# TensorE's implied semaphore waits left out, and 61 transposes of the identity ahead of phase one's last ones

## The chip, the core and the metric

One core of a Trainium2 chip runs the kernel in one launch. The metric is the device time of one execution in microseconds; lower is better. PE is TensorE, DVE VectorE, ACT ScalarE, POOL GpSimd, SP SyncE.

## The reference

x is 2 x 1024 x 128, float32. Two blocks, each inside a residual, with a layer norm on either side:

```python
x = x + _layernorm(_L0_attn_ref(_layernorm(x), ...))   # gated linear attention, 16 heads of 8
x = x + _layernorm(_L0_ffn_ref(_layernorm(x), ...))    # 6 layers, each:
#   x = attn_layer(shift_tokens(x), ...) + x     16 heads of 64, windows of 32 that also see the window before
#   x = ffn_layer(shift_tokens(x), ...) + x      layer norm, a * gelu(gate), hidden size 341
```

An attention layer projects q, k and v (128 to 1024 each), scales q and k to length one, turns them by rotary tables, and lets each window of 32 tokens attend to itself and to the window before it.

## The kernel before

**Phase one** (`phase_one`) does the first block. Its end matters here. PE multiplies by Wout (L332), DVE takes the moments of the result, normalises, adds the residual and normalises again (L412), while PE has nothing to do. Then PE transposes the 16 normalised tiles (L338, each waits for its own tile), ACT copies them to XS, and phase two begins.

**Phase two** (`phase_two`) does the six layers. The unit is a tile: 128 tokens of one of the two sequences; a pair is the two tiles of one position. There are 8 pairs in a layer, 48 in all, 96 tiles. The loops are Python loops, so the program is a straight stream of instructions without branches. `run(step)` writes one step for each tile, as a software pipeline written out by hand: step a projects tile a, treats tile t = a.lag(3) (transposes of the heads, scores, probabilities, v projection) and tile o = a.lag(4) (values), and, in the first or second half of a pair, the parts of the feed-forward of earlier pairs f, g and w. Each engine has its own `step`, and the engines meet through semaphores alone.

PE's step, in order: k projection (`project`, two banks of 512 columns); first key turn (`turn_heads(t, 0, 0)`, four transposes); in a first half the first query turn (`turn_queries(0)`); q projection, first bank; in a second half the first query turn; in a first half the layer norm's transposes (`xm`); second key turn; in a first half the second query turn; q projection, second bank; in a second half the second query turn and the last part of W1; the masks (L1059); the scores (`scores`, L1071, 128 small matmuls); the v projection; then transposes of xn, or W2 (L1210); the values (`values`, L1108, 64 small matmuls); W1 in a first half (L1054); the transposes of the probabilities (L1040); Wo in a second half (L1221).

A projection of a tile takes three matmuls for each bank (L1025 to L1027: the high part of x by the high part of w, high by low, low by high), and in each layer's first two or three tiles, where the split weights are not ready, the whole float32 matmul of L1022 (`whole_weights`). A float32 matmul is two matmul instructions on PE, a transpose is one; each has a weight load before it. So a pair of tiles in the middle of a layer is 510 matmuls and 510 loads.

Waits: `pe.wait_ge(semaphore, value)` ahead of an instruction. The last wait of a group rides on the instruction itself; the others become semaphore instructions of their own on the same engine, of one or two waits each. They stand in the profile's views as EVENT_SEMAPHORE of the engine PEldq, with the line of a wait; L58 is the helper `wait`, and L1037 is in `weights_ready`. Semaphores that the text names: `x_split` (POOL has split the tokens), `k_squared`, `q_squared` (ACT has squared a bank), `k_turned`, `q_turned` (DVE has rotated), `k_hat`, `q_hat` (POOL has normalised a half of the heads, `normalise`, L930: first k, then q), `tk_out`, `tq_out` (ACT has copied turned heads), `v_out`, `v_shifted`, `pt_out`.

Of the kernel before, what the change touches and what calls it, by code (L numbers as in the profile page):

```python
# [21 lines left out]
P = 128  # L22
# [3 lines left out]
POS = LENGTH // P  # L26
# [22 lines left out]
RSQRT_SEED = 0x5F3759DF  # L49
SMALL_LOADED = 16 * (2 + 2 + 2 + 2 * NCH + 1)  # L50
X_READY = POS + TILES // 2
ROW_HALVES = ((0, 0), (64, 1))
# [72 lines left out]
def phase_one(nc, stack, new_sem, new_sb, bank, env):  # L125
# [76 lines left out]
    with nc.Block() as block:  # L202
# [60 lines left out]
        def _(pe):  # L263
# [64 lines left out]
            for j in range(NB):  # L328
                pe.wait_ge(mixed, j + 1)
                for i in range(4):  # L330
                    t = 4 * j + i
                    last = nc.tensor.matmul(bank(4 + j)[:, i * P:(i + 1) * P], xnT[:, t * P:(t + 1) * P],  # L332
                                            wout[:, :], start=True, stop=True)
                last.then_inc(y_done, 1)
            for j in range(NB):
                for i in range(4):
                    pe.wait_ge(x_normed, 4 * j + i + 1)
                    last = nc.tensor.transpose(bank(j)[:, i * P:(i + 1) * P], xn[:, 4 * j + i, :], ident[:, :])  # L338
                last.then_inc(x_turned, 1)
# [276 lines left out]
def phase_two(nc, stack, new_sem, new_sb, bank, env):  # L616
# [176 lines left out]
    with nc.Block() as block:  # L793
# [76 lines left out]
        INIT = 9  # L870
# [145 lines left out]
        def _(pe):  # L1016
# [11 lines left out]

            def weights_ready(a, n):
                if whole_weights(a, n):  # L1030
                    if n < 2:
                        pe.wait_ge(wkq_in, (a.layer + 1) * 32)
                    else:
                        pe.wait_ge(wv_in, (a.layer + 1) * 16)
                else:
                    for half in range(2):
                        pe.wait_ge(w_split[half], a.layer * (W_CHUNKS // 2) + n + 1)  # L1037
# [59 lines left out]
            def values(o, squared):  # L1097

                pe.wait_ge(pt_out, o.index * 2 + 2)
                for h2 in range(PAIRS):  # L1100
# [14 lines left out]
            def step(a):  # L1115
                t, o = a.lag(3), a.lag(4)
                w, f, g = a.back(2), a.back(3), a.back(3)
                first_half, second_half = a.seq == 0, a.seq == 1

                def turn_queries(j):  # L1120
                    pe.wait_ge(q_hat, t.index * 2 + 1 + j)
                    if j == 0:
                        wait(pe, pt_out, t.index * 2)
                    else:
                        pe.wait_ge(tq_out, t.index * 2 + 1)
                    turn_heads(t, 1, j).then_inc(tq_done, 1)

                if a.live:

                    if whole_weights(a, 0):  # L1130
                        pe.wait_ge(x_ready, x_parts(a))
                    else:
                        pe.wait_ge(x_split, splits(a))
                    weights_ready(a, 0)
                    wait(pe, k_squared, a.index * 2)
                    wait(pe, k_turned, a.index)
                    wait(pe, v_out, (a.index - 3) * 2)
                    for j in range(2):
                        project(a, j, j).then_inc(k_done, 1)
                if t.live:  # L1140
                    pe.wait_ge(k_hat, t.index * 2 + 1)
                    wait(pe, pt_out, t.index * 2 - 1)
# [4 lines left out]
                def project_q(j):  # L1147
                    wait(pe, o_out, o.index * 2 + j - 1)
                    if j == 0:
                        wait(pe, q_squared, a.index * 2)  # L1150
                        wait(pe, q_turned, a.index)
                        weights_ready(a, 1)
# [6 lines left out]
                if first_half and f.live:  # L1159

                    pe.wait_ge(xm_ready, f.pair + 1)
                    wait(pe, x_ready, f.pair + POS)
                    normed = a.back(1)
                    if normed.live:
                        pe.wait_ge(norm_ready, normed.pair + 1)
                    for b in range(2):
# [4 lines left out]
                if t.live:  # L1171
                    pe.wait_ge(k_hat, t.index * 2 + 2)
                    pe.wait_ge(tk_out, t.index * 2 + 1)
# [13 lines left out]
                if t.live:  # L1187
                    pe.wait_ge(tk_out, t.index * 2 + 2)
                    pe.wait_ge(init, INIT)
                    put_mask(t, 0)  # L1190
# [3 lines left out]
                if t.live:  # L1194
                    weights_ready(t, 2)
                    pe.wait_ge(k_squared, so_far(a.lag(-1)) * 2)
                    pe.wait_ge(k_turned, so_far(a.lag(-1)))
                    for half in range(2):
# [6 lines left out]
                if second_half and g.live:  # L1205
                    pe.wait_ge(w2_in, (g.layer + 1) * 32)
                    pe.wait_ge(u_ready, g.pair + 1)
                    pe.wait_ge(u_last_ready, g.pair + 1)
# [4 lines left out]
                if o.live:  # L1213

                    pe.wait_ge(v_shifted[o.seq], (o.pair + 1) * 16)
                    pe.wait_ge(q_turned, so_far(a.lag(-1)))
                    values(o, so_far(a.lag(-1)) * 2)
# [8 lines left out]
                if first_half and f.live:  # L1226
                    pe.wait_ge(w1_in, (f.layer + 1) * 16)
                    pe.wait_ge(xnT_ready, f.pair + 1)
# [11 lines left out]
                if second_half and w.live:  # L1240
                    pe.wait_ge(wo_in, (w.layer + 1) * 16)
                    pe.wait_ge(o_out, w.index * 2 + 4)
# [467 lines left out]
```

## Time and profile before

| | us |
|---|---|
| median of 3 runs | 1696.12 |
| lowest and highest | 1693.49 and 1696.28 |
| the profiled execution's own time | 1694.73 |
| its span, first to last instruction | 1692.9 |

The span is what the profile's views divide. Times in a view count from the start of the span. The mean granted clock of TensorE in it is 0.978 of 2.4 GHz. Matmuls are pipelined: their starts are measured, their ends are modelled, so neighbouring rows overlap. "issue" as the cause of idle time means that the profile shows nothing that the engine waited for.

### The profile page before, as it was taken

The numbers are of one execution on the slowest core, as the hardware profiler recorded it, in microseconds if no ns is written. First come the engines' busy times: TensorE is split into PE (matmuls) and PEld (weight loads), VectorE is DVE, ScalarE is ACT, GpSimd is POOL, SyncE is SP. The second block draws the span as 40 slices with busy tenths as digits, with TensorE's granted clock in tenths as the row PEclk, the third lists the DMA queues.
The fourth block names the chain that finished last, engine by engine and source line by source line (L and its number), as shares of the span: only waits on it lengthen the run. The fifth ranks groups of instructions, "written<-read, shape, count | busy, mean of one in ns | idle before, by whom it ended". The sixth has DMA issues, their size and how long they took to land.

```text
span 1692.9 us, 59960 instructions
## 1 busy us (share of the span) xinstructions
PE 1581.3 (93%) x24668; PEld 1247.4 (74%) x24668; DVE 1533.0 (91%) x2860; ACT 1231.1 (73%) x2300; POOL 1484.2 (88%) x1591
## 2 busy tenths in 40 slices
PE   6864799999999999999999999999999999999985
PEld 2342577887788777788877888878888877888773
DVE  6997899999999999999999999999999999999954
ACT  4012577887878878878788788787887888878863
POOL 3955998999999999999999999999998999999932
PEclk9987799999999999999999999999999999999997
DMA  5000111211212111212111211111211111211111
GB/s 158 0 1 3 29 35 51 67 47 31 58 55 58 58 41 46 63 36 70 55 40 36 67 56 57 43 46 43 70 49 50 58 43 31 71 43 43 35 33 34
DMA packets 48206, 80.76 MB, mean 48 GB/s; under 512 B 13428, under 2 KB 32258, under 8 KB 47810
## 3 DMA queue, kind: packets, MB, share of 16 engines
q1 hardware_dynamic: 47938, 76.94, 16.0%
q8 instruction: 198, 3.24, 0.8%
q14 instruction: 70, 0.57, 0.1%
HBM read 25.80 MB, written 1.05 MB: 16 GB/s over the span
## 4 chain that ended last, share of the span: by engine, by line
PE 64%; POOL 20%; issue 4%; ACT 2%; DVE 1%; POOLq 0%; DVEq 0%; ACTq 0%
PE PS L1040 13%; PE PS L1108 9%; PE PS L1221 7%; PE PS L1071 6%; PE PS L1025 6%; PE PS L1054 6%; POOL kq L930 6%; PE PS L1027 5%; PE PS L1026 5%; POOL kq L894 4%; POOL kq L897 4%; POOL sqr L902 3%; PE PS L1210 3%; PE PS L1059 2%; PE PS L1022 1%
## 5 line engine op out<-in xcount | busy, mean ns | idle before, releaser
L930 POOL TENSOR_TENSOR kq<-kq,inv 128x512 f32<-128x512 f32 x384 | 395.0, 1050 | 12.6 <-DVE inv L1452 10.1
L894 POOL TENSOR_TENSOR kq<-kq,kq_sin 128x512 f32<-128x512 f32 x192 | 250.4, 1304 | 37.8 <-DVE kq_sin L1426 37.8
L1426 DVE TENSOR_TENSOR kq<-PS,turn_tab 128x1024 f32<-128x1024 f32 x192 | 233.7, 1217 | 31.1 <-issue 14.9
L902 POOL TENSOR_TENSOR sqr<-sqr 128x512 f32<-128x512 f32 x192 | 242.7, 1282 | 6.2 <-ACT sqr L1256 5.7
L897 POOL TENSOR_TENSOR kq<-kq,kq_sin 128x512 f32<-128x512 f32 x192 | 246.5, 1284 | 0.0
L1298 ACT ACTIVATE pT<-PS 64x512 f32<-64x512 f32 x384 | 227.4, 592 | 21.4 <-PE PS L1040 14.0
L1025 PE MATMUL PS<-w_hi,x_hi 128*128 128x512 f32 x492 | 228.4, 464 | 11.5 <-ACT sqr L1256 11.4
L1426 DVE TENSOR_TENSOR kq_sin<-PS,turn_tab 128x1024 f32<-128x1024 f32 x192 | 233.1, 1214 | 0.0
L1256 ACT ACTIVATE sqr<-PS 128x512 f32<-128x512 f32 x384 | 207.7, 599 | 25.0 <-DVE kq_sin L1426 24.9
L1040 PE MATMUL PS<-ident,kq 128*128 128x128 f32 x1536 | 213.6, 275 | 2.4 <-ACT pT L1298 1.0
L1040 PEld LDWEIGHTS PS<-ident,kq 128*128 128x128 f32 x1536 | 178.3, 141 | 48.5 <-issue 25.7
L1267 ACT ACTIVATE kT<-PS 128x512 f32<-128x512 f32 x192 | 115.6, 602 | 132.0 <-PE PS L1040 131.0
L1027 PE MATMUL PS<-w_hi,x_lo 128*128 128x512 f32 x492 | 195.8, 398 | 0.0
L1026 PE MATMUL PS<-w_lo,x_hi 128*128 128x512 f32 x492 | 194.4, 395 | 0.0
L1108 PE MATMUL PS<-pT,vs 128*64 128x64 f32 x3072 | 189.7, 225 | 0.2 <-issue 0.2
L1108 PE MATMUL PS<-pT,vn 128*64 128x64 f32 x3072 | 185.4, 222 | 0.2 <-issue 0.2
L1108 PEld LDWEIGHTS PS<-pT,vs 128*64 128x64 f32 x3072 | 159.6, 138 | 25.6 <-issue 25.6
L1221 PE MATMUL PS<-o_T,w_o 128*128 128x256 f32 x768 | 173.8, 379 | 0.8 <-ACT o_T L1261 0.8
L1071 PEld LDWEIGHTS PS<-kT,q_T 64*32 64x32 f32 x12288 | 129.6, 105 | 50.9 <-issue 50.9
L1071 PE MATMUL PS<-kT,q_T 64*32 64x64 f32 x12288 | 150.4, 225 | 13.3 <-issue 13.1
L1108 PEld LDWEIGHTS PS<-pT,vn 128*64 128x64 f32 x3072 | 160.3, 138 | 0.3 <-issue 0.3
L1221 PEld LDWEIGHTS PS<-o_T,w_o 128*128 128x128 f32 x768 | 142.0, 190 | 18.3 <-issue 0.9
(152 smaller groups left out, 3553.7 us busy)
## 6 DMA issues: line engine op xcount, KB each, us to landing
vs<-vn SPq DMA_DIRECT2D x96, 384.0 KB, 3.7
vs<-vn SPq DMA_DIRECT2D x94, 128.0 KB, 3.4
wkq<-in_Wqkv SPq DMA_DIRECT2D x12, 512.0 KB, 5.5
rope_in<-in_rope SPq DMA_DIRECT2D x48, 128.0 KB, 3.7
w_v<-in_Wqkv SPq DMA_DIRECT2D x6, 512.0 KB, 5.7
w_o<-in_Wo SPq DMA_DIRECT2D x6, 512.0 KB, 5.9
w<-in_W SPq DMA_DIRECT2D x6, 341.0 KB, 5.4
X<-in_x SPq DMA_DIRECT2D x2, 512.0 KB, 4.8
```

Source lines behind the costliest of these rows:

```text
L894: nc.gpsimd.tensor_tensor(whole[:, :, 0:HALF], whole[:, :, 0:HALF], sines[:, :, HALF:DH], ALU.add)
L897: nc.gpsimd.tensor_tensor(whole[:, :, HALF:DH], whole[:, :, HALF:DH], sines[:, :, 0:HALF], ALU.add).then_inc(done, 1)
L902: nc.gpsimd.tensor_tensor(part[:, :, 0:HALF], part[:, :, 0:HALF], part[:, :, HALF:DH], ALU.add).then_inc(done, 1)
L930: nc.gpsimd.tensor_tensor(part, part, by.unsqueeze(2).to_broadcast([P, 8, DH]), ALU.mult).then_inc(hat, 1)
L1025: nc.tensor.matmul(bank(b), hi, w_hi[:, columns], start=True, stop=False)
L1026: nc.tensor.matmul(bank(b), hi, w_lo[:, columns], start=False, stop=False)
L1027: return nc.tensor.matmul(bank(b), lo, w_hi[:, columns], start=False, stop=True)
L1040: return nc.tensor.transpose(dst, src, ident[:, :])
L1071: last = nc.tensor.matmul(bank(S_BANK + odd)[WIN * g:WIN * g + WIN, block_at * KEYS:(block_at + 1) * KEYS], qT[rows, h2, WIN * win:WIN * w ...
L1108: last = nc.tensor.matmul(out[:, :, parity, :], val[:, h * DH:(h + 1) * DH], pT[:, odd, i, h2 % 4, :, :], start=True, stop=True, skip_grou ...
L1221: last = nc.tensor.matmul(bank(WO_BANK)[:, 0:TWO], wo[:, h2, :], oT[:, h2, :, :].rearrange("p b t -> p (b t)"), start=(h2 == 0), stop=(h2 ...
L1426: return nc.vector.tensor_tensor(dst, src, wide(turn_tab[a.par][:, n, c, :]), ALU.mult)
```

## The change

It does two things, both on PE. In phase one it puts 61 transposes of the identity, into bank 0, ahead of L338; nothing waits for them and they wait for nothing. In phase two it leaves out waits that others imply: on `k_turned`, `q_turned`, `norm_ready`, `x_ready`, `u_ready`; on weights, `init`, `w1_in`, `w2_in` and `wo_in` but for the steps in which they are new; on `k_squared` and `q_squared` ahead of the projections once the pipeline is full; on `k_hat` and the first `q_hat` where x_split implies them (`halves_later`). The second key turn waits for the second `q_hat` instead of the second `k_hat`, and the wait on `pt_out` ahead of the values stays only where no probabilities are made in the step.

```diff
+WARM_UP = 61
...
                 last.then_inc(y_done, 1)
+            for _ in range(WARM_UP):
+                nc.tensor.transpose(bank(0)[:, 0:P], ident[:, :], ident[:, :])
             for j in range(NB):
                 for i in range(4):
                     pe.wait_ge(x_normed, 4 * j + i + 1)
...
             def weights_ready(a, n):
+
+                if a.index % (2 * POS) not in (0, (2, 3, 2)[n]):
+                    return
                 if whole_weights(a, n):
...
             def values(o, squared):
 
-                pe.wait_ge(pt_out, o.index * 2 + 2)
                 for h2 in range(PAIRS):
...
+                halves_later = a.live and a.lag(4).live and not whole_weights(a, 0)
+
                 def turn_queries(j):
-                    pe.wait_ge(q_hat, t.index * 2 + 1 + j)
                     if j == 0:
+                        if not halves_later:
+                            pe.wait_ge(q_hat, t.index * 2 + 1)
                         wait(pe, pt_out, t.index * 2)
...
                     weights_ready(a, 0)
-                    wait(pe, k_squared, a.index * 2)
-                    wait(pe, k_turned, a.index)
+                    if not a.lag(4).live:
+                        wait(pe, k_squared, a.index * 2)
                     wait(pe, v_out, (a.index - 3) * 2)
...
                 if t.live:
-                    pe.wait_ge(k_hat, t.index * 2 + 1)
+                    if not halves_later:
+                        pe.wait_ge(k_hat, t.index * 2 + 1)
                     wait(pe, pt_out, t.index * 2 - 1)
...
                     if j == 0:
-                        wait(pe, q_squared, a.index * 2)
-                        wait(pe, q_turned, a.index)
+                        if not a.lag(5).live:
+                            wait(pe, q_squared, a.index * 2)
                         weights_ready(a, 1)
...
                     pe.wait_ge(xm_ready, f.pair + 1)
-                    wait(pe, x_ready, f.pair + POS)
-                    normed = a.back(1)
-                    if normed.live:
-                        pe.wait_ge(norm_ready, normed.pair + 1)
...
                 if t.live:
-                    pe.wait_ge(k_hat, t.index * 2 + 2)
+                    pe.wait_ge(q_hat, t.index * 2 + 2)
                     pe.wait_ge(tk_out, t.index * 2 + 1)
...
                     pe.wait_ge(tk_out, t.index * 2 + 2)
-                    pe.wait_ge(init, INIT)
+                    if t.index == 0:
+                        pe.wait_ge(init, INIT)
...
                     weights_ready(t, 2)
                     pe.wait_ge(k_squared, so_far(a.lag(-1)) * 2)
-                    pe.wait_ge(k_turned, so_far(a.lag(-1)))
...
-                    pe.wait_ge(w2_in, (g.layer + 1) * 32)
-                    pe.wait_ge(u_ready, g.pair + 1)
+                    if g.pos == 0:
+                        pe.wait_ge(w2_in, (g.layer + 1) * 32)
                     pe.wait_ge(u_last_ready, g.pair + 1)
...
                     pe.wait_ge(v_shifted[o.seq], (o.pair + 1) * 16)
-                    pe.wait_ge(q_turned, so_far(a.lag(-1)))
+                    if not t.live:
+                        pe.wait_ge(pt_out, o.index * 2 + 2)
                     values(o, so_far(a.lag(-1)) * 2)
...
-                    pe.wait_ge(w1_in, (f.layer + 1) * 16)
+                    if f.pos == 0:
+                        pe.wait_ge(w1_in, (f.layer + 1) * 16)
...
-                    pe.wait_ge(wo_in, (w.layer + 1) * 16)
+                    if w.pos == 0:
+                        pe.wait_ge(wo_in, (w.layer + 1) * 16)
```

## Rows read from the trace of the kernel before

**Rows 1.** The page: busy time by engine, and the chain that ended last.
```profile
PE 1581.3 (93%) x24668; PEld 1247.4 (74%) x24668; DVE 1533.0 (91%) x2860; ACT 1231.1 (73%) x2300; POOL 1484.2 (88%) x1591
...
PE 64%; POOL 20%; issue 4%; ACT 2%; DVE 1%; POOLq 0%; DVEq 0%; ACTq 0%
```

**Rows 2.** Windows: stretch, length, busy (count) PE, PEld, DVE, ACT, POOL; clock, DMA.
```profile
214.56:431.19 216.63, 212.42 (x3556) 173.36 (x3555) 202.23 (x371) 172.73 (x326) 202.46 (x223) 1.00 0.17 48
431.19:678.03 246.84, 244.06 (x4068) 198.43 (x4067) 232.93 (x428) 199.61 (x375) 232.04 (x256) 1.00 0.18 51
678.03:924.02 245.99, 243.76 (x4067) 198.38 (x4066) 233.03 (x429) 199.23 (x375) 232.00 (x256) 1.00 0.18 52
924.02:1168.45 244.43, 243.42 (x4068) 198.22 (x4067) 232.76 (x427) 199.60 (x375) 232.30 (x257) 1.00 0.18 52
1168.45:1414.95 246.50, 244.20 (x4067) 198.54 (x4067) 232.61 (x428) 199.62 (x375) 231.86 (x255) 1.00 0.18 51
1414.95:1599.44 184.49, 182.35 (x3058) 150.03 (x3057) 174.14 (x321) 148.19 (x279) 173.95 (x195) 1.00 0.16 45
678.03:829.66 151.63, 151.19 (x2548) 124.66 (x2547) 145.28 (x268) 123.37 (x233) 144.79 (x163) 1.00 0.21 59
1323.33:1414.95 91.62, 91.62 (x1521) 73.46 (x1521) 87.43 (x161) 75.72 (x143) 87.24 (x94) 1.00 0.14 41
678.03:709.13 31.10, 30.76 (x507) 24.30 (x506) 30.22 (x56) 25.50 (x49) 30.17 (x34) 1.00 0.21 57
1076.63:1106.72 30.09, 30.07 (x512) 25.05 (x511) 28.74 (x54) 24.45 (x47) 28.58 (x33) 1.00 0.15 42
```

**Rows 3.** Timeline of PE, four tiles' scores: start, length, count [idle before <- cause].
```profile
308.40 1.12 PE L1071 MATMUL PS<-kT,q_T 64*32 64x64 f32 x90
...
553.04 1.43 PE L1071 MATMUL PS<-kT,q_T 64*32 64x64 f32 x122
554.76 0.31 PE L1071 MATMUL PS<-kT,q_T 64*32 64x64 f32 x6 [0.28 <-issue]
...
584.30 1.32 PE L1071 MATMUL PS<-kT,q_T 64*32 64x64 f32 x108
...
829.66 1.48 PE L1071 MATMUL PS<-kT,q_T 64*32 64x64 f32 x128
```

**Rows 4.** The page's DMA queues: transfers, MB, share of the 16 engines.
```profile
q8 instruction: 198, 3.24, 0.8%
```

**Rows 5.** Source view of L1125: semaphore instructions, duration least/median/most in ns.
```profile
L1125 PEldq EVENT_SEMAPHORE x96: 51/51/51, 180.9 to 1642.4; - x96
```

**Rows 6.** Timeline of PE in a second half, around the second query turn.
```profile
826.07 1.15 PE L1040 MATMUL PS<-ident,kq 128*128 128x128 f32 x8
...
827.29 0.39 PE L1026 MATMUL PS<-w_lo,x_hi 128*128 128x512 f32 x1
827.52 0.40 PE L1027 MATMUL PS<-w_hi,x_lo 128*128 128x512 f32 x1
827.80 0.63 PE L1040 MATMUL PS<-ident,kq 128*128 128x128 f32 x4
828.27 1.03 PE L1054 MATMUL PS<-xnT,w 128*85 128x256 f32 x4
```

**Rows 7.** Timeline of PE: the end of the values, and the v projection.
```profile
820.63 0.29 PE L1108 MATMUL PS<-pT,vn 128*64 128x64 f32 x4
820.85 0.70 PE L1054 MATMUL PS<-xnT,w 128*128 128x256 f32 x2
...
831.07 0.50 PE L1025 MATMUL PS<-w_hi,x_hi 128*128 128x512 f32 x1
```

**Rows 8.** Timeline of POOL: second half of `normalise`, first k, then q.
```profile
822.71 2.06 POOL L930 TENSOR_TENSOR kq<-kq,inv 128x512 f32<-128x512 f32 x2
```

**Rows 9.** Timeline of PE at the end of phase one.
```profile
139.52 4.34 PE L338 MATMUL PS<-ident,xn 128*128 128x128 f32 x16 [15.24 <-DVE xn L412]
```

**Rows 10.** Windows view, columns as in rows 2, ahead of L338.
```profile
132.80:139.50 6.70, 0.00 (x0) 0.00 (x0) 6.60 (x32) 0.00 (x0) 2.02 (x3) 0.50 0.00 0
```

## The prediction

> **What bounds the kernel now.** I first read the page's busy shares and its chain: PE is busy 93% of the span and holds 64% of the chain, so what PE is spared can reach the end [rows 1]. But a share is a mean; so I cut the steady part (214 to 1599 us) into layers with the windows view, from the first scores matmul of one layer to that of the next [rows 2]. The same work, 4067 or 4068 matmuls and as many loads, takes 246.84, 245.99, 244.43 and 246.50 us. In two stretches of [rows 2] PE is busy nearly all the time (151.19 of 151.63, 91.62 of 91.62); the first covers a layer's pairs 0 to 4 and the second its pairs 5 to 7, so together they are one clean layer: 243.25 us. DVE has 145.28 of the 151.63 us and POOL 144.79, so behind PE there are some 6.4 us in five pairs, 1.3 us per pair.
>
> What makes a layer longer than 243.25? I went down to PE's timeline around the scores (L1071, 128 matmuls of 64 columns, the fastest stream of instructions in the kernel). In an undisturbed tile they are one row, 1.48 us. In others the row is broken by a gap whose cause is "issue": the profile shows nothing that it waited for [rows 3]. It breaks after 122 matmuls at 553.04, after 108 one pair later (584.30), and after 90 at 308.40. The break walks back 14 matmuls per pair, so it is tied to a place in PE's instruction stream. The DMA section names it: queue q8 fetches instructions in 198 transfers, 3.24 MB, 16.4 KB each [rows 4]; 49336 loads and matmuls [rows 1] and some 1500 semaphore instructions over 198 transfers give 257 each, so a block of 256. A pair of tiles has 1020 loads and matmuls and, counted from the code, 32 semaphore instructions: 1052 = 4 x 256 + 28, and 28 instructions are the 14 matmuls. I read: the first instruction of a block comes late when most of the block before it was scores, which are used up faster than anything else. It happens only while the break stands after matmul 88 to 127 (31 of the 90 tiles in the six windows). From 678.03 to 829.66 the break goes from matmul 76 to 11, and nothing is lost [rows 2]. This takes part in the sum because PE is the bound: the pairs grow by what the gaps last.
>
> **The change, part by part.**
>
> *Fewer waits.* PE carries one wait on the load itself; the others go as semaphore instructions of 51 ns with up to two waits each [rows 5]; L1125, a second wait in each of 96 tiles, has its 96. So n waits cost (n-1)/2 of them, rounded up. Before, a step has 16: k projection 3, first key turn 1, first query turn 1, q projection 2, layer norm turn or W2 1, second key turn 1, second query turn 1, mask 1, v projection 2, values 2, W1 or Wo 1. After, 3 stay: k projection 1 (x_split, v_out), second key turn 1 (q_hat, tk_out), values 1 (v_shifted, q_squared). A pair falls from 1052 to 1026. With the extra waits of each layer's first steps a layer falls from 8384 instructions (32.75 blocks) to 8134 + 58 = 8192, which is 32 blocks exactly. So the break stops walking: it comes back to the same matmul in each layer.
>
> *Where it stops.* The 61 transposes are 61 loads and 61 matmuls, 122 instructions, ahead of all of phase two. At 308.40 the break stood after matmul 90; 97 semaphore instructions ahead of it go and 122 come, so the scores start 25 instructions later in the stream and the break comes about 12 matmuls earlier, after 77. At 553.04: 289 go, 122 come, the break moves 83 matmuls on, to 205, and less the 128 of a block that is 77 again. Over all steady tiles it lies between 70 and 82: inside the region where nothing was lost.
>
> *The sum.* Four whole layers: 983.76 - 4 x 243.25 = 10.8 us. Layer 1 from its second pair: 216.63 against 243.25 less a clean first pair of 31.10 = 212.15, 4.5 us. Layer 6, six pairs: 184.49 against 151.63 + 30.09 = 181.72, 2.8 us [rows 2]. Together 18.1 us, or 0.58 per broken tile. Two more broken tiles lie just outside and should mend too, 1.2 us; two in the last 70 us stay. Sum 19.3 us.
>
> *Semaphore time itself.* Most of these instructions run while the array has work queued, and cost nothing. At two seams I looked for a price. In second halves the second query turn starts 0.28 after the last projection matmul started, where projections follow each other by 0.23, and its four transposes take 0.47 to the next matmul where 0.44 is four by 0.11 [rows 6]: 0.08 us, 47 times, 3.8 us. This one goes, as tq_out alone now rides on the load. The v projection after the scores loses two. It starts 0.07 before the modelled end of the scores of [rows 3]; the W1 matmul after the values, whose semaphore instruction is long past, also starts 0.07 before the end of the values [rows 7]. So this seam is the array's own and I take 0; the bound is 2 x 51 ns in 94 tiles, 9.6 us more. A loss there I exclude: nothing is added. The second key turn keeps its instruction.
>
> *The moved wait.* The second key turn now waits for q_hat, not k_hat, 2. In second halves POOL ends that at 824.77 and PE comes to this turn at about 826.5, in the middle of the eight transposes from 826.07 [rows 6, 8]; 1.4 us is the least that I found over the tiles. Behind it on PE would stand the rest of the step; it does not bind. The other waits dropped are implied by waits that stay (a square follows its rotation, a split token follows POOL's normalising), so no stall is expected in their place.
>
> *The transposes.* PE is idle for 15.24 us before L338, which starts at 139.52 on DVE's xn [rows 9]. 61 by 0.11 us (the pace of [rows 6], at 2.4 GHz) are 6.7, by twice that at 1.2 GHz 13.4: both fit, cost 0. Do they gain? They end by 131 (138 at 1.2 GHz); from 132.80 to 139.50 the granted clock was 0.50 with PE idle [rows 10], and in the fast case PE is idle there again. So 0; the bounds are 0 and -2.2 us (half of the 4.34 us of L338 itself, if all of it hung on the clock).
>
> Total: 1694.7 (profiled execution; span 1692.9) - 19.3 - 3.8 = 1671.6. The median of the runs shown is 1696.12, 1.4 above the profiled one, so I give **1673**.
>
> **A rule against.** The rows put 0.58 us on a block that begins late in the scores. The Trainium skill, "Runtime: NRT & Kernel Launch", section "Instruction fetch mechanics", has the same blocks (16 KiB, 256 instructions) but says that crossing one costs a DMA tail-bump, "mostly hidden". By that rule the place of the crossing would be worth nothing, and only the 3.8 us would be left: 1691, or 1692 as a median. The trace agrees on the size of a block, not on the crossing being hidden inside the scores.
>
> **The rivals.**
> 1. *The break stops in the wrong place* (slower). Since a layer is exactly 32 blocks, what is decided once holds for all. If the 61 transposes counted 61 instructions and not 122 (a repeated load of the same identity left out), the break would stand after matmul 101 to 112 in all steady tiles, and 94 x 0.58 = 54.5 us would be paid where 19.3 is now: 1671.6 + 54.5 = 1726, median 1727. It decides from the point where the break passes matmul 88. Against it: every matmul in the trace has a load of its own, also where it repeats the one before [rows 1, 2].
> 2. *The gaps stay*, since they follow data transfers on the DMA rings and not the block's place: they vary from 0.1 to 1.2 us, which speaks for a part of that. Then 1692. Against it: 14 matmuls per pair.
> 3. *The semaphore time at the v seam was exposed after all*: 9.6 us more, 1663.
> 4. *DVE or POOL takes over* behind a faster PE. A clean pair of 30.09 has 28.74 of DVE [rows 2] and goes to 30.01, so DVE would have to lose 1.3 us first; if it took back a third of the gain, 1680.
>
> **Numbers.** The forecast 0.78, rival 1 0.07, rival 2 0.08, rival 3 0.06, rival 4 0.01. A measurement of this kernel can tell about 0.2%, 3.4 us. Faster: 0.78 + 0.06 + 0.01 and a quarter of rival 2, 0.87. Same: the rest of rival 2, 0.06. Slower: 0.07. The range 1664 to 1682 goes down nearly to rival 3 and up to the case in which half of the gaps stay (1673 + 9.6).
>
> **What would show it.** Right: layers of about 242.6 us, all alike; scores rows of x128 and 1.48 us; "PE PS L1071 <- issue" near 1 us in total; some 1140 semaphore instructions fewer; a 2.4 GHz stretch after 124 that ends before 139.5; L338 still at 139.5. Wrong: broken scores rows in steady tiles (rivals 1 and 2 by their number), L1025 after the scores starting earlier against their end (rival 3), PE waiting for POOL kq at the second key turn, or idle on DVE (rival 4).

## The result, and the profile after

| | before | changed |
|---|---|---|
| median, us (runs) | 1694.87 (4) | 1677.24 (4) |
| lowest and highest | 1693.49 and 1696.28 | 1676.85 and 1677.83 |
| profiled execution, its span | 1694.73, 1692.9 | 1677.83, 1676.0 |

The ratio is 0.9888, 95% interval [0.9876, 0.9900]: 17.6 us less by the medians, 16.9 by the profiled executions, where the sum of the prediction had 23.1. In the changed kernel lines are numbered a little higher: the scores are L1077, transposes L1046, projections L1028 to L1030, whole weights L1025, W1 L1060, masks L1065, values L1113, Wo L1227; L341 is what L338 was.

The page after: busy time, the fetch queue, the chain.

```profile
PE 1582.0 (94%) x24729; PEld 1252.5 (75%) x24729; DVE 1536.5 (92%) x2860; ACT 1229.9 (73%) x2300; POOL 1483.9 (89%) x1591
...
q8 instruction: 194, 3.18, 0.8%
...
PE 59%; POOL 24%; issue 4%; DVE 2%; ACT 2%; POOLq 0%; DVEq 0%; ACTq 0%
```

194 blocks where there were 198 [rows 4], and 61 matmuls more than in [rows 1]: the stream is as long as was counted. PE holds less of the chain and POOL more.

The windows after, cut from scores to scores as in [rows 2], same columns.

```profile
213.96:430.49 216.53, 211.99 (x3555) 173.75 (x3555) 206.56 (x375) 172.91 (x326) 202.00 (x223) 0.99 0.17 48
430.49:673.39 242.90, 242.30 (x4067) 198.05 (x4067) 232.70 (x428) 199.37 (x375) 231.99 (x256) 1.00 0.19 52
673.39:916.37 242.98, 242.38 (x4067) 198.06 (x4067) 232.78 (x428) 199.25 (x375) 231.92 (x256) 1.00 0.19 52
916.37:1159.35 242.98, 242.37 (x4067) 198.04 (x4067) 232.61 (x428) 199.36 (x375) 232.16 (x256) 1.00 0.19 52
1159.35:1402.28 242.93, 242.31 (x4068) 198.08 (x4067) 232.73 (x428) 199.36 (x375) 232.05 (x256) 1.00 0.19 52
1402.28:1583.72 181.44, 180.84 (x3057) 149.68 (x3057) 174.00 (x321) 148.06 (x279) 173.35 (x195) 1.00 0.16 46
```

The four whole layers are alike to 0.1 us and 12.0 us shorter together. The last stretch gives 3.05. But the first, from the third tile to the end of layer 1, gives 0.10 where the prediction had 4.5; that stretch needs explaining.

Timeline of PE: a row of scores that was cut at 553.04 before [rows 3], and the second query turn of a second half.

```profile
551.87 1.48 PE L1077 MATMUL PS<-kT,q_T 64*32 64x64 f32 x128
...
822.72 0.40 PE L1030 MATMUL PS<-w_hi,x_lo 128*128 128x512 f32 x1
822.96 0.62 PE L1046 MATMUL PS<-ident,kq 128*128 128x128 f32 x4
823.41 1.03 PE L1060 MATMUL PS<-xnT,w 128*85 128x256 f32 x4
```

95 of the 96 scores rows are whole (x128); only the last tile, at 1627.07, is cut, by 0.46 us. The turn starts 0.24 after the last projection matmul (0.28 before) and takes 0.45 to the next (0.47 before, [rows 6]): 0.06 us, and middle pairs take 30.03 where they took 30.09.

The start of phase two is where it went wrong. Timelines of DVE, then POOL, then PE in the changed kernel, in the same 14 us:

```profile
207.19 1.28 DVE L1492 COPY o_T<-PS 128x512 f32<-128x512 f32 x2
208.39 6.38 DVE L1570 TENSOR_TENSOR w_lo<-w_v,w_hi 128x512 fp32r<-128x512 f32 x1
214.69 1.21 DVE L1642 TENSOR_REDUCE ss<-sqr 128x32 f32<-128x1024 f32 x1
```
```profile
207.51 2.08 POOL L933 TENSOR_TENSOR kq<-kq,inv 128x512 f32<-128x512 f32 x2
209.52 1.32 POOL L897 TENSOR_TENSOR kq<-kq,kq_sin 128x512 f32<-128x512 f32 x1
210.77 1.30 POOL L900 TENSOR_TENSOR kq<-kq,kq_sin 128x512 f32<-128x512 f32 x1
212.00 0.22 POOL L965 TENSOR_TENSOR xm<-xm,first 128x2 f32<-128x2 f32 x1
212.15 2.07 POOL L933 TENSOR_TENSOR kq<-kq,inv 128x512 f32<-128x512 f32 x2
218.23 1.26 POOL L897 TENSOR_TENSOR kq<-kq,kq_sin 128x512 f32<-128x512 f32 x1 [4.02 <-DVE kq_sin L1434]
```
```profile
219.48 0.75 PE L1028 MATMUL PS<-w_hi,x_hi 128*128 128x512 f32 x1 [4.04 <-ACT sqr L1264]
```

One subtraction of VectorE (`rest_of_weights`, the low part of the value weights) takes 6.38 us; POOL works without a pause until 214.22 and only then does it end. In the kernel before, the same instruction took 1.45 us at 209.27, in the middle of a like run of POOL. Behind it ACT waits for DVE, PE for ACT, and POOL for DVE. The delay reaches PE through POOL's probabilities. Their eight transposes, first in the kernel before, then in the changed one:

```profile
221.62 1.09 PE L1040 MATMUL PS<-ident,pn 128*128 128x128 f32 x8 [1.40 <-POOL pn L988]
```
```profile
225.07 1.09 PE L1046 MATMUL PS<-ident,pn 128*128 128x128 f32 x8 [0.43 <-POOL pn L991]
```

The fifth tile's scores start at 248.74, 3.1 us later than before (245.68), though three cut rows ahead of it are whole now. From there to the 93rd tile the change gains 18.8 us, and behind it 1.2.

One more wait is new, at the first tile's second key turn, which now waits for the second `q_hat` (0.19 us of waiting at 180.47 before):

```profile
181.34 0.66 PE L1046 MATMUL PS<-ident,kq 128*128 128x128 f32 x4 [1.97 <-POOL kq L933]
```

The first scores follow at 185.30, where they started at 183.31. It costs nothing in the end: the third tile's scores start at 213.96, before at 214.56.

PE at the end of phase one (timeline), and the windows view of the idle stretch ahead of L341:

```profile
123.49 6.82 PE L337 MATMUL PS<-ident 128*128 128x128 f32 x61
139.08 4.49 PE L341 MATMUL PS<-ident,xn 128*128 128x128 f32 x16 [8.77 <-DVE xn L415]
```
```profile
134.17:139.08 4.91, 0.00 (x1) 0.00 (x1) 4.81 (x23) 0.00 (x0) 0.68 (x2) 0.50 0.00 0
```

The 61 transposes took 6.82 us inside the idle time, the clock was at half again for the last 4.9 us, and L341 was no shorter for them (4.34 before, [rows 9]).

### The profile page after: what moved, and what is told of

It reads as the page before. It is cut to its first block, busy times and chain, and to the rows that moved or that the text cites. A ratio compares the mean times of both kernels' runs of the same rounds, so it can differ in the third digit from the quotient of the medians.

```text
span 1676.0 us, 58941 instructions
## 1 busy us (share of the span) xinstructions
PE 1582.0 (94%) x24729; PEld 1252.5 (75%) x24729; DVE 1536.5 (92%) x2860; ACT 1229.9 (73%) x2300; POOL 1483.9 (89%) x1591
## 4 chain that ended last, share of the span: by engine, by line
PE 59%; POOL 24%; issue 4%; DVE 2%; ACT 2%; POOLq 0%; DVEq 0%; ACTq 0%
PE PS L1046 12%; PE PS L1113 8%; PE PS L1227 7%; POOL kq L933 7%; PE PS L1028 6%; PE PS L1060 6%; PE PS L1077 5%; PE PS L1030 5%; PE PS L1029 5%; POOL kq L897 5%; POOL kq L900 4%; POOL sqr L905 4%; PE PS L1215 3%; PE PS L1065 2%; POOL w_lo L914 1%
## 5 line engine op out<-in xcount | busy, mean ns | idle before, releaser
L933 POOL TENSOR_TENSOR kq<-kq,inv 128x512 f32<-128x512 f32 x384 | 396.3, 1056 | 11.8 <-DVE inv L1460 8.6
L1028 PE MATMUL PS<-w_hi,x_hi 128*128 128x512 f32 x492 | 228.8, 465 | 14.4 <-ACT sqr L1264 14.3
L1046 PE MATMUL PS<-ident,kq 128*128 128x128 f32 x1536 | 212.7, 275 | 4.3 <-POOL kq L933 2.6
L1046 PEld LDWEIGHTS PS<-ident,kq 128*128 128x128 f32 x1536 | 177.6, 141 | 47.7 <-issue 12.6
L1030 PE MATMUL PS<-w_hi,x_lo 128*128 128x512 f32 x492 | 196.0, 398 | 0.0
L1113 PE MATMUL PS<-pT,vs 128*64 128x64 f32 x3072 | 190.4, 226 | 0.1
L1113 PE MATMUL PS<-pT,vn 128*64 128x64 f32 x3072 | 186.3, 223 | 0.0
L1113 PEld LDWEIGHTS PS<-pT,vs 128*64 128x64 f32 x3072 | 162.5, 138 | 26.0 <-issue 26.0
L1227 PE MATMUL PS<-o_T,w_o 128*128 128x256 f32 x768 | 173.8, 379 | 0.7 <-ACT o_T L1269 0.7
L1113 PEld LDWEIGHTS PS<-pT,vn 128*64 128x64 f32 x3072 | 162.9, 139 | 0.0
L1227 PEld LDWEIGHTS PS<-o_T,w_o 128*128 128x128 f32 x768 | 142.2, 190 | 18.2 <-ACT o_T L1269 0.8
L1077 PEld LDWEIGHTS PS<-kT,q_T 64*32 64x32 f32 x12288 | 126.8, 105 | 33.5 <-issue 33.5
L1060 PE MATMUL PS<-xnT,w 128*128 128x256 f32 (+1 forms) x576 | 147.6, 393 | 3.7 <-ACT ge L1313 3.0
```

Source lines behind the costliest of these rows:

```text
L933: nc.gpsimd.tensor_tensor(part, part, by.unsqueeze(2).to_broadcast([P, 8, DH]), ALU.mult).then_inc(hat, 1)
L1028: nc.tensor.matmul(bank(b), hi, w_hi[:, columns], start=True, stop=False)
L1030: return nc.tensor.matmul(bank(b), lo, w_hi[:, columns], start=False, stop=True)
L1046: return nc.tensor.transpose(dst, src, ident[:, :])
L1060: return nc.tensor.matmul(bank(b)[0:m, columns], w1[:, part * HIDDEN + c0:part * HIDDEN + c0 + m], xnT[:, :], start=True, stop=True)
L1113: last = nc.tensor.matmul(out[:, :, parity, :], val[:, h * DH:(h + 1) * DH], pT[:, odd, i, h2 % 4, :, :], start=True, stop=True, skip_grou ...
```

## The experiments

What each left out or undid is in its diff. The middle columns are read from the trace of the profiled execution: scores rows that are over 0.07 us longer than a whole one (cut) with what they lose in sum, the start of the fifth tile's scores, and the time of VectorE's subtraction.

Some traces are of fast executions: with 30 transposes the trace is of the one of 1683.32, where the times go up to 1693.46; with 90, 1674.49 (up to 1677.12); with the transposes alone, 1690.29 (up to 1694.12); with 20, 1690.50 (1689.74 to 1700.34). So the rows cut in them may be fewer than in the median execution. The kernel before, timed beside the others, had medians of 1697.1 to 1698.7, and 1694.87 beside the change; kernels are compared by their ratios to it, or within the traces.

| kernel | median (or one time) | ratio, 95% | rows cut, us | fifth tile | subtraction |
|---|---|---|---|---|---|
| before | | | 35, 21.2 | 245.68 | 1.45 |
| changed, 61 | 1677.24 | 0.9888 [0.9876, 0.9900] | 1, 0.5 | 248.74 | 6.38 |
| no transposes | 1680.10 | 0.9896 [0.9875, 0.9918] | 1, 0.2 | 249.58 | 6.38 |
| 20 transposes | 1694.54 | 0.9986 [0.9968, 1.0004] | 25, 13.6 | 248.93 | 6.37 |
| 30 transposes | 1688.98 | 0.9954 [0.9933, 0.9975] | 13, 8.9 | 246.67 | 1.46 |
| 90 transposes | 1676.78 | 0.9873 [0.9858, 0.9888] | 0, 0 | 246.75 | 1.46 |
| transposes alone | 1693.34 | 0.9974 [0.9964, 0.9984] | 20, 12.4 | 248.71 | 6.36 |

### The place of the break

No transposes, and 30 of them, with the waits left out as in the change:

```diff
-WARM_UP = 61
+WARM_UP = 0
```

> The waits left out as in the change, without the 61 transposes. Counted from the code the break then stands 132 to 144 matmuls behind the start of the scores in all steady tiles, so it has moved out of the scores into the v projection. If the place of the break and the semaphore instructions are all that the change gives (my theory), the steady layers take 242.9 to 243.0 us each as with the transposes, no scores row is broken, and the total is 1672 to 1680; the spread is for what the first tiles of layer 1 do. If the transposes bring a gain of their own (a warmer PE at the start of phase two, or only a break inside matmuls 70 to 82 is harmless), the total is over 1680: up to 2.2 us more for the first, 54 us more for the second.

Measured 1680.1, on the upper edge (one of the four at 1675.64). The scores are whole, but the layers take 243.1 to 243.6 where the change has 242.9: 2.6 us between the fifth and the 93rd tile. Laid beside the kernel with 90 transposes, matmul by matmul, the lost time stands where a block begins: in 8 of the 12 blocks that begin in transposes, up to 0.56 us each, and in 6 of the 36 that begin in the values. The 88 breaks inside the scores, now after matmul 4 to 16, cost nothing. So a break outside the scores is not always free, as I had taken it to be, and in the traces the transposes are worth some 2.6 us, by the place that they give the breaks; the ratios of the two kernels overlap.

```diff
-WARM_UP = 61
+WARM_UP = 30
```

> The change with 30 transposes in place of 61: 62 instructions fewer, so the break stands 31 matmuls later, after matmul 102 to 114 in 92 of 96 tiles. Theory: each of these tiles pays the mean of 0.58 us that the kernel before shows for breaks there, 92 x 0.58 = 53 us; the total is 1730 (1715 to 1745), the layers some 9.3 us longer than 242.9 each, and nearly every scores row is cut. Rival (the gaps follow data transfers, or the semaphore instructions, and not the place): within 3 us of the changed kernel, 1674 to 1681.

Both theories missed: 1688.98, and in the trace (of the execution of 1683.32) 13 rows cut and not 92. Two cut rows, PE's timeline:

```profile
306.72 1.31 PE L1077 MATMUL PS<-kT,q_T 64*32 64x64 f32 x108
309.35 0.41 PE L1077 MATMUL PS<-kT,q_T 64*32 64x64 f32 x20 [1.32 <-issue]
...
582.04 1.30 PE L1077 MATMUL PS<-kT,q_T 64*32 64x64 f32 x107
583.54 0.42 PE L1077 MATMUL PS<-kT,q_T 64*32 64x64 f32 x21 [0.20 <-issue]
```

Where a row is cut, it is cut at the matmul that the count gave (102 to 114). But most are not cut. The single transfers of q8 in the trace show why. For every tile with the break behind matmul 88 I took the time from the start of the block's transfer to its first instruction on PE:

```
                     break after   tiles  cut  least..most when cut   median of all
before               88 to 127     38     34   2.21 .. 2.88 us        2.39
  of these           101 to 107     4      4   2.21 .. 2.39           2.35
30 transposes        101 to 107    51      0   -                      7.50
30 transposes        108 to 114    41     13   2.32 .. 2.73           2.94
changed, 61          71 to 83      92      0   -                      9.5
```

A block can be used 2.2 to 2.9 us after its transfer begins (of which the transfer is about 1 us). In the kernel before, the transfer began so late in nearly every such tile; at the same matmul, with the waits out, it began 7.5 us ahead in the middle tile. The blocks that begin late outside the scores fit: in the kernel without transposes the transfers of those 8 and 6 began 2.4 to 3.1 us ahead, those of the 88 in the scores 9.2 us or more. So two things set the price of a crossing: how fast the 256 instructions are used up, and how far ahead their successor was asked for. The prediction had only the first. Data transfers do not explain the late start: in the kernel before, ahead of the scores at 262.24, the trace has no transfer at all from 256 us until q8's own at 261.38.

The kernel before with the transposes alone:

```diff
+WARM_UP = 61
...
+            for _ in range(WARM_UP):
+                nc.tensor.transpose(bank(0)[:, 0:P], ident[:, :], ident[:, :])
```

> The kernel before with the 61 transposes alone, all waits kept. The break still walks 14 matmuls per pair, only shifted: 31 tiles have it behind matmul 88 where the kernel before has 36 (35 of them with a gap). Theory: about the same gaps, 31 x 0.58 = 18 us in place of 21, so 3 us less than before: 1691, with what the first tiles do 1687 to 1697. Rival (the transposes themselves bring the gain of 17.6 us, the waits nothing): 1677.

1693.34: little of the gain is in the transposes. 31 tiles had the break there, as counted, 20 of them were cut. In the traces the saving of 8.8 us in cut rows shows as 4.4; the subtraction took 6.36 us here too, and the fifth tile came 3.0 us later than before.

### What sets the start of a transfer

I formed a theory: the sequencer reads ahead of PE, and semaphore instructions hold that up. With 20 transposes, that of the second key turn stands ahead of the block's first instruction in nearly all tiles.

```diff
-WARM_UP = 61
+WARM_UP = 20
```

> The change with 20 transposes in place of 30 or 61: the break stands after matmul 117 to 124 in first halves and 112 to 117 in second halves. Revised theory from the fetch transfers (queue q8): the transfer of the next block starts 1.2 us or more after the last semaphore instruction ahead of the block's first instructions, since TensorE's sequencer reads ahead only up to such an instruction. With 30 transposes the one of the second key turn stood behind that place in most tiles, with 20 it stands 3 to 20 instructions ahead of it in nearly all. So most first halves are cut by 0.4 to 0.7 us and most second halves by 0 to 0.4: 20 to 35 us in total, 1705 (1695 to 1715). Rival A (the place alone, as in the prediction): 92 x 0.55 = 50 us, 1727. Rival B (data transfers on the rings decide, place and semaphore instructions don't): as with 30 transposes, 1683 to 1690.

1694.54, just under the range and, by the ratio, no clear gain over the kernel before: more rows cut than with 30 transposes (25 for 13), far fewer than by the place alone. The leads fell, as expected, but less: median 2.70 us in the 69 tiles with the break after 115 or later, against 7.50 and 2.94 above. It speaks for the theory, weakly, as the shorter distance in instructions would do some of this too. A short lead was not enough by itself either: 30 rows here had a lead under 2.95 us and were not cut by more than 0.07 us. The test of the instructions themselves:

```diff
-WARM_UP = 61
+WARM_UP = 16
...
+                        pe.wait_ge(q_hat, t.index * 2 + 2)
                         pe.wait_ge(tq_out, t.index * 2 + 1)
...
-                    if t.index == 0:
-                        pe.wait_ge(init, INIT)
+                    pe.wait_ge(init, INIT)
```

> The changed kernel with 16 transposes and with two semaphore instructions put back into every tile, ahead of the second query turn (q_hat) and ahead of the first mask (init); neither has anything to wait for. The break then stands after matmul 101 to 121 in the 19 tiles from the third on, after 86 to 101 in the next 16, and further ahead after that. With 30 transposes and without these two, none of the 29 tiles with the break after matmul 102 to 107 was cut, since the block's transfer began 2.8 to 8.3 us ahead of its first instruction. Theory (semaphore instructions hold back the sequencer's reading ahead): in most of these 35 tiles the lead falls to 2.3 to 2.7 us, as in the kernel before, and at least 20 of them are cut, by 0.3 to 1.1 us each; 12 to 18 us in total, and 3 more for the seam, so 1690 to 1698. Rival (they have no part in it; the 15 of 92 of that run were chance): 3 to 8 tiles cut, 1681 to 1685.

One time, 1686.24, between the two. Of the 35 tiles, 11 were cut, 8.1 us. With the break at 108 or later it was 10 of 13 (13 of 41 with 30 transposes), but at 88 to 107 only 1 of 22, with leads of about 7 us: these two instructions alone don't bring the kernel before back. The theory in its general form falls. That leaving the waits out moved the transfers ahead is shown; which of the 13 per step did it stays open. Those at the projections and the first turns were not put back one by one.

### The seams

```diff
+                        pe.wait_ge(q_hat, t.index * 2 + 2)
                         pe.wait_ge(tq_out, t.index * 2 + 1)
```

> The changed kernel with the wait on q_hat put back ahead of the second query turn in every tile: 96 semaphore instructions more, the break walks 8 matmuls per layer from 77 down to 30 and stays harmless. By the sum of the prediction each second half pays 0.08 us: middle pairs go from 30.03 to 30.10, 3.8 us in total. If the forecast was right about the seam and the 0.06 found between the kernels before and after came from it, at least 0.05 per pair returns; if it came from elsewhere (a shorter masks or projection seam), the pairs stay at 30.03.

Middle pairs go from 30.03 to 30.08, whole layers from 242.9 to 243.1 and 243.3; one time of 1679.5. The gain at this seam is real and comes from this wait, at 0.05 to 0.06 us for the 0.08 of the sum.

```diff
+                    if not whole_weights(t, 2) and t.index % (2 * POS) != 2:
+                        for half in range(2):
+                            pe.wait_ge(w_split[half], t.layer * (W_CHUNKS // 2) + 3)
                     pe.wait_ge(k_squared, so_far(a.lag(-1)) * 2)
+                    pe.wait_ge(k_turned, so_far(a.lag(-1)))
```

> The changed kernel with the waits ahead of the v projection put back (k_turned, and in tiles 3 to 15 of a layer the two on the split weights): one or two semaphore instructions more per tile at the seam where the prediction took 0 and kept 9.6 us as a bound. If the seam is the array's own, pairs stay at 30.02 and the seam from the last scores matmul to the v projection at 146 ns. If the semaphore instructions stand in the open there, each tile pays up to 0.1 us: pairs of 30.2, and 9 us in total. The break walks from 77 to 5 and is harmless until the last layer, where it passes the start of the scores in a few tiles.

Pairs of 30.02 in layers 2 and 3 and the seam at 146 ns, as in all the kernels: the prediction's 0 was right, and rival 3 is out. Its last layers show something else. With the break after fewer than some 35 matmuls they lose again (layer 5 takes 244.63), 0.1 to 0.6 us at a time, at the starts of blocks whose transfers began 2.3 to 2.8 us ahead, in the values, the projections and the transposes. The scores stay whole until layer 6, where two rows are cut by 0.6 us together.

### The subtraction of 6.38 us

Is it the operation, or the wait for POOL? It was made in two, 8 columns and 504:

```diff
+                if l == 0 and n == 2:
+                    few, s = slice(s.start, s.start + 8), slice(s.start + 8, s.stop)
+                    nc.vector.tensor_tensor(w_lo[:, few], weights(chunk)[:, 0:8], w_hi[:, few].bitcast(F32),
+                                            ALU.subtract)
...
```

> The changed kernel, in which the one VectorE subtraction that took 6.38 us (the low part of the value weights of layer 1, second half) is made in two: first 8 columns, then the other 504. Same work, one instruction more. Theory (it stood waiting until GpSimd's run of instructions was over): the piece of 8 columns takes 4 us or more, since it waits for the same thing, and the total stays 1676 to 1679. Rival (the operation itself was slow, in its data or its size): the 8 columns take about 0.1 us and the 504 take over 5 us. If neither takes over 1.5 us, the collision is a matter of a few ten ns of arrival, and the total is some 4.5 us lower.

DVE's timeline, and the end of POOL's run beside it:

```profile
209.00 5.84 DVE L1572 TENSOR_TENSOR w_lo<-w_v,w_hi 128x8 fp32r<-128x8 f32 x1
214.76 0.67 DVE L1574 TENSOR_TENSOR w_lo<-w_v,w_hi 128x504 fp32r<-128x504 f32 x1
```
```profile
212.77 2.03 POOL L933 TENSOR_TENSOR kq<-kq,inv 128x512 f32<-128x512 f32 x2
```

8 columns took 5.84 us and ended at 214.84; POOL's last instruction ended at 214.80. The 504 others took 0.67. It is a wait, and one for the whole run of POOL. Then the same subtraction at another place in the step:

```diff
+                if l == 0 and n == 2 and not early:
+                    return
...
+                if a.index == 4:
+                    rest_of_weights(0, 2, v_done, True)
                 if a.live:
                     dve.wait_ge(q_done, a.index * 2 + 2)
```

> The changed kernel; VectorE makes the subtraction that took 6.38 us (low part of the value weights of layer 1, second half) earlier in the same step, between the rotations of the keys and those of the queries, where GpSimd has to wait for VectorE's rotation soon. Theory (it stood waiting for GpSimd's unbroken run of instructions): it takes 0.7 to 2.5 us there, and what it costs the rotation behind it is 1 to 2 us, so 4.7 - 1.5 = 3 us less than the changed kernel, 1674 (1671 to 1676). Rival (this operation is slow wherever it stands): still over 5 us and 1677 or more.

1677.78 (ratio 0.9882 [0.9867, 0.9896]), and 5.15 us for the subtraction: the numbers are the rival's, not the theory's. But that the operation itself is slow is ruled out by the 504 columns in 0.67 us. The choice of the place was wrong: there too POOL had work without a pause, and the subtraction waited for its end. DVE, then POOL:

```profile
200.42 5.15 DVE L1572 TENSOR_TENSOR w_lo<-w_v,w_hi 128x512 fp32r<-128x512 f32 x1
```
```profile
203.72 1.29 POOL L905 TENSOR_TENSOR sqr<-sqr 128x512 f32<-128x512 f32 x1
209.03 1.27 POOL L905 TENSOR_TENSOR sqr<-sqr 128x512 f32<-128x512 f32 x1 [4.01 <-ACT sqr L1264]
```

POOL's run ended at 205.01, the subtraction at 205.57. So it was given to POOL:

```diff
+                if l == 0 and n == 2:
+                    chunk, s = 2 * n + 1, slice((2 * n + 1) * BANK, (2 * n + 2) * BANK)
+                    pool.wait_ge(w_rounded, l * W_CHUNKS + chunk + 1)
+                    nc.gpsimd.tensor_tensor(w_lo[:, s], weights(chunk), w_hi[:, s].bitcast(F32),
+                                            ALU.subtract).then_inc(w_split[1], 1)
...
+                if l == 0 and n == 2:
+                    return
```

> The changed kernel; GpSimd makes both halves of the low part of layer 1's value weights, so VectorE's subtraction of 6.38 us is gone and GpSimd has one of 1.3 us more in the same step. Theory: VectorE is no longer held, GpSimd comes 1.3 us later: 1677.2 - 4.7 + 1.3 = 1674 (1672 to 1676), and the second pair of layer 1 goes from 34.8 to about 31.5. Rival (GpSimd is what the first tiles wait for anyway, so the time only moves): 1677 or more.

1675.28, ratio 0.9860 [0.9846, 0.9873]. The fifth tile starts at 247.31, 1.4 us ahead of the change's; the forecast of 3.4 was too much. Last, the break moved to matmul 42 to 54, alone and with this edit:

```diff
-WARM_UP = 61
+WARM_UP = 90
```

> The change with 90 transposes: the break stands after matmul 42 to 54 in all steady tiles, also in the first and the last three. Steady layers as with 61, 242.9 to 243.0 us each; the last tile's 0.46 us comes back. 90 transposes take 10 us at the full clock and up to 20 at half; the idle stretch ahead of the first token's transpose is 15.24, so the start of phase two stays or comes up to 3 us later. Total 1677 (1674 to 1681). If the start of phase two runs at the full clock for it (the transposes now end nearer to it), 2 us less. What the VectorE subtraction of 6.38 us does here is open; without it 4.7 us less.

1676.78; no row is cut. In the profiled run, the fastest with 1674.49, the subtraction took 1.46 us; the three others took 1676.60 to 1677.12, as if it had waited in them, which no trace shows.

> The same with 90 transposes in place of 61: the break leaves the first and the last scores too. Theory: 0.5 to 1 us less than the kernel with 61 and the same edit, 1673 (1671 to 1675), and the range over its runs is no wider than 2 us, since nothing depends on which engine comes first in the first tiles. Rival: the collision comes back at another instruction of VectorE with two inputs from SBUF and the runs spread over 3 us as before.

1674.66 (1673.89 to 1675.12, 5 runs), ratio 0.9855 [0.9842, 0.9869]: the fastest of all, 0.3% under the change by the ratios, and a spread of 1.2 us. The clash is gone and nothing is cut. By the ratio it is not clear of the kernel with 61 and the same edit (0.9860).

Over all traces the subtraction, where it stood at its own place, is either 1.45 to 1.46 us or 6.34 to 6.38 (5.84 for the 8 columns), and the fifth tile starts, in kernels that don't move it, at 246.5 to 246.8 in the first case and at 248.6 to 249.6 in the second (the kernel before apart): about 2 us or more. Even without it the fifth tile comes 0.8 to 1.1 later than before, though rows ahead of it are no longer cut. With 90 transposes:

```profile
221.41 1.60 PE L1046 MATMUL PS<-ident,pn 128*128 128x128 f32 x8 [2.02 <-POOL pn L991]
```

PE waits 2.02 us for POOL's probabilities where it waited 1.40 before, and goes on only 0.2 us earlier: POOL was the bound in these tiles, and the time of PE's gaps went into its wait. Then comes the clock. The windows view of these 24 matmuls, before and with 90 transposes (columns as in [rows 2]):

```profile
221.62:225.82 4.20, 4.20 (x25) 3.81 (x25) 3.79 (x14) 3.58 (x7) 4.20 (x5) 1.00 0.43 125
```
```profile
221.41:227.28 5.87, 5.87 (x24) 5.15 (x25) 3.60 (x13) 3.27 (x6) 5.87 (x7) 0.71 0.31 89
```

In the kernel before the granted clock stays at 1.00 from 197.66 to 1600 us. In every other kernel it falls to 0.50 once in the first tiles; here it does so behind the idle 2.02 us, from 221.84 for 3.4 us, and the same 24 matmuls take 5.87 us in place of 4.20. That the longer wait makes it fall is not shown. In the changed kernel it falls at 219.50, behind the idle 4.04 us, and PE still waits for POOL afterwards, so there the clash sets the time.

## Why the prediction was right or wrong

- **The count of the stream**: right. A layer is 32 blocks, the 61 transposes are 122 instructions, and the break stands after matmul 71 to 83 in every steady tile (70 to 82 forecast).
- **The gaps in the steady part**: their sum was near. 18.8 us came between the fifth and the 93rd tile, where the prediction had 20.8 (17.3 in gaps, 3.5 at the seam).
- **Semaphore time at the second query turn**: right in kind, mis-sized: 0.06 per pair, not 0.08, 1 us in all. The other 1 us is that a layer without gaps is not 243.25 - 0.64 but 242.94. **At the v seam**: 0, right.
- **The moved wait**: right in the steady tiles, where PE doesn't wait at the second key turn. In the first tile it waits 1.97 us (0.19 before), so the 1.4 us that the prediction gave as the least slack over the tiles does not hold there; it is made good by the third tile. **The transposes' cost of 0**: right, L341 starts at 139.08.
- **The step that failed** is "The sum" where it takes every gap as time on the path. It counted about 1.8 us for the rows cut ahead of the fifth tile. There POOL was the bound, so they gave nothing. And it had no term for what else changes in the first tiles when PE comes earlier. The values reached VectorE earlier, a clash between VectorE and POOL went the other way, and PE got POOL's probabilities at 225.07 in place of 221.62. So the fifth tile came 3.1 us late where it was to be 1.8 early: 4.9 of the 6.2 us missed. Without the clash it would still come 0.8 to 1.1 late, since the clock fell there behind PE's wait and the next 24 matmuls took 1.7 us more.
- **The mechanism was half of it**, though the sum did not suffer: "the first instruction of a block comes late when most of the block before it was scores" holds only if its transfer begins under about 3 us ahead. The change moved the break and brought the transfers forward at once, so the forecast was met without the second condition being known; in that there was luck. Rival 1, priced at 1727, would not have come true: with the break at the matmuls it names the time is 1689 (30 transposes). The rule from the Trainium skill ("Runtime: NRT & Kernel Launch", "Instruction fetch mechanics"), that a crossing is mostly hidden, gave 1691 and was wrong for the kernel before (34 of the 38 crossings behind matmul 88 cut their row), but it describes most crossings once the transfers start early.
- **Rival 2** (the gaps stay) is out, and so is **rival 4** in the steady part: middle pairs follow PE at 30.03. In the first tiles DVE and POOL did take over, which the prediction had given a chance of 0.01.

Of the two cuts foreseen in the last 70 us one was there, 0.46 us.

## What to carry to other kernels

Where one engine works through hundreds of tiny instructions (here 128 matmuls with their loads in 1.48 us), count its stream in blocks of 256, and look in the trace at when each block's transfer begins: under 3 us ahead of its use, in a fast stretch, it can be late. Waits that others imply can cost more than their 51 ns: with them, the transfers began later. And before adding up gaps of the busiest engine, mark off the tiles at the start, where the pipeline fills and another engine is the bound: gaps there are worth nothing, and coming earlier can lose, by a clash of two other engines or by a lower clock behind the engine's wait.

## What the runs showed of the hardware

- A VectorE instruction with both inputs in SBUF stood still for as long as GpSimd's run of back-to-back instructions lasted: 5.84 us for 8 columns, where the 504 behind them took 0.67, and over half a dozen instructions of GpSimd. The Trainium skill, "SBUF — State Buffer", section "Who interferes with whom", says that a VectorE instruction with two SBUF inputs contends with a GpSimd instruction that reads SBUF; for VectorE's two-port modes it adds that the one that issues first keeps the shared ports for its whole instruction while the other blocks. The traces agree with the first and show more: the subtraction lost to one instruction of GpSimd after another.
- Who wins is close: with starts at 208.82, 208.94, 209.03 and 209.27 it took 1.45 us, with starts at 208.22, 208.33, 208.39, 208.45, 208.61, 209.00 and 209.24 it waited. What sorts them is POOL's own place: the first four started 0.14 us behind the start of the second of POOL's two L933 instructions (L930 before), the seven 0.84 to 0.89 us behind the start of the first.
- Eight transposes and 16 Wo matmuls from 221.41 took 5.87 us with the clock at 0.50 for 3.4 of them, and 4.20 at 1.00. In the kernel before PE had idled 1.40 us ahead of them, with 90 transposes 2.02.
- An instruction block could be used 2.2 to 3.0 us after the start of its 16 KB transfer, and in phase two's steady part was asked for anywhere from 2.2 to 12 us ahead. Late blocks cost 0.1 to 1.2 us in the scores of the kernel before, and up to 0.6 us in transposes, values and projections.
